# Two adding scatters of a graph and expert layer moved from the loop into the tail

### Which function is being tuned?

```python
def _L0_gnn_ref(x, edge_src, edge_dst, adj_vals, w_nbr, w_own, bias):
    h = x @ w_nbr
    msgs = adj_vals[:, None] * h[edge_src]
    agg = jax.ops.segment_sum(msgs, edge_dst, num_segments=x.shape[0])
    return agg + x @ w_own + bias

def _L0_ffn_ref(x, Wr, br, ln_g, ln_b, W1, b1, W2, b2):
    ...
    logits = xt @ Wr + br
    probs = jax.nn.softmax(logits, axis=-1)
    top_p, top_idx = jax.lax.top_k(probs, TOP_K)
    weights = top_p / top_p.sum(axis=-1, keepdims=True)
    ...
    xe = xn[None, :, :] * ln_g[:, None, :] + ln_b[:, None, :]
    h = jax.nn.gelu(jnp.einsum('end,edh->enh', xe, W1) + b1[:, None, :], approximate=False)
    y = jnp.einsum('enh,ehd->end', h, W2) + b2[:, None, :]
    ...
    out = (weights[:, :, None] * sel).sum(axis=1)

x = x + _L0_gnn_ref(_layernorm(x, axis=-1), src, dst, edge_weight, ...)
x = x + _L0_ffn_ref(_layernorm(x, axis=-1)[None], ...)[0]
```

### Which lines change?

The adds of expert tiles 35 and 37 are left out of the loop's last two steps and issued in the tail: 35 behind that of tile 39, in front of the bucket scatters of node tile 23, and 37 behind that of tile 41, in front of those of node tile 24. Counts of landed adds follow the new order. The results of 35 and 37 are held in the space of two node tiles of `xs` that were stored long before, and the row numbers of every expert tile get a column of their own.

```diff
+    LATE = [FIRST - 7, FIRST - 5]
+    TAIL = [FIRST - 3, LATE[0], FIRST - 2, FIRST - 1, LATE[1]]
+    ADDS = [a for a in range(FIRST - 3) if a not in LATE] + TAIL + list(range(FIRST, MT))
+    def added(a):
+
+        return ADDS.index(a) + 1
...
-        y, y_idx = sb("y", NY * D), sb("y_idx", NY, I32)
+        y, y_idx = sb("y", NY * D), sb("y_idx", MT, I32)
...
+        def outputs_of(a):
+
+            if a in LATE:
+                return xs[:, LATE.index(a) * D:(LATE.index(a) + 1) * D]
+            return y[:, a % NY * D:(a % NY + 1) * D]
...
             def add_rows(a):
                 pool.wait_ge(m_y, a + 1)
-                if a:
-                    pool.wait_ge(m_sum, 16 * a)
+                if added(a) > 1:
+                    pool.wait_ge(m_sum, 16 * (added(a) - 1))
...
-                k = a % NY
                 pool.indirect_dma_start(
-                    out=out, out_offset=bass.IndirectOffsetOnAxis(ap=y_idx[:, k:k + 1], axis=0),
-                    in_=y[:, k * D:(k + 1) * D], in_offset=None, compute_op=ALU.add).then_inc(m_sum, 16)
+                    out=out, out_offset=bass.IndirectOffsetOnAxis(ap=y_idx[:, a:a + 1], axis=0),
+                    in_=outputs_of(a), in_offset=None, compute_op=ALU.add).then_inc(m_sum, 16)
...
-                if a:
+                if a and a - 1 not in LATE:
                     add_rows(a - 1)
...
             gathers(NG - 1, slice(CG // 2, CG))
-            add_rows(FIRST - 3)
+            for a in TAIL[0:2]:
+                add_rows(a)
             to_buckets(NT - 2)
-            add_rows(FIRST - 2)
-            add_rows(FIRST - 1)
+            for a in TAIL[2:]:
+                add_rows(a)
             to_buckets(NT - 1)
-            for a in range(FIRST, SURE):
+            for a in ADDS[ADDS.index(FIRST):SURE]:
                 add_rows(a)
...
-                if a >= NY:
-                    dve.wait_ge(m_sum, 16 * (a - NY + 1))
+                if a in LATE:
+                    dve.wait_ge(x1_out, 16 * (LATE.index(a) + 1))
+                elif a >= NY and a - NY not in LATE:
+                    dve.wait_ge(m_sum, 16 * added(a - NY))
```

More of the change, by code:

```diff
@@ L407, in adds_from @@
                         adds_from(a + 1)
-                    pool.wait_ge(m_sum, 16 * a + 16)
+                    pool.wait_ge(m_sum, 16 * added(a))
                     pool.sem_inc(carried, 1)
@@ L735, in rows_back @@
             def rows_back(a):
-                k, w = a % NY, a % NW
-                at, back = y[:, k * D:(k + 1) * D], xe[:, a % NX * ROW:(a % NX + 1) * ROW]
+                w = a % NW
+                at, back = outputs_of(a), xe[:, a % NX * ROW:(a % NX + 1) * ROW]
                 dve.wait_ge(m_o, a + 1)
-                if a >= NY:
-                    dve.wait_ge(m_sum, 16 * (a - NY + 1))
+                if a in LATE:
+                    dve.wait_ge(x1_out, 16 * (LATE.index(a) + 1))
+                elif a >= NY and a - NY not in LATE:
+                    dve.wait_ge(m_sum, 16 * added(a - NY))
                 dve.tensor_tensor(at, ps_o[:, 0, 0:D], wx[:, w * WX + AT_B2:(w + 1) * WX], ALU.add).then_inc(m_yb, 1)
-                dve.tensor_copy(y_idx[:, k:k + 1], back[:, D:D + 1])
+                dve.tensor_copy(y_idx[:, a:a + 1], back[:, D:D + 1])
                 dve.wait_ge(m_yb, a + 1)
```

### Where does the old version spend its time?

One profiled execution on the slowest core, in us unless ns is written; L12 is line 12 of the kernel. 1 busy time (PEld: TensorE's weight loads), 2 busy tenths in 40 slices (PEclk: granted clock), 3 DMA queues, 4 the chain that ended last, 5 costly groups with the idle time before them and its releaser, 6 DMA issues. The chain is left out here.

```text
span 769.0 us, 15899 instructions
## 1 busy us (share of the span) xinstructions
PE 677.7 (88%) x4820; PEld 639.8 (83%) x4820; DVE 468.7 (61%) x2552; ACT 249.8 (32%) x756; POOL 518.8 (67%) x524
## 2 busy tenths in 40 slices
PE   0475789999999999998998999999899999999993
PEld 0364679899999989998898998989888898899993
DVE  7977657756766576557556655855666475776110
ACT  3841023223423233332224232223323223344341
POOL 7767756777777777777777777777777775322211
PEclk9997679999999999999999999999999999999997
DMA  9869955776677557666756675576667566576641
GB/s 289 289 238 276 401 182 173 240 210 198 202 224 240 167 179 245 222 180 186 241 175 181 232 233 171 180 246 189 173 225 238 168 179 220 141 212 211 182 139 17
DMA packets 59080, 159.47 MB, mean 207 GB/s; under 512 B 10928, under 2 KB 36784, under 8 KB 50928
## 3 DMA queue, kind: packets, MB, share of 16 engines
q1 hardware_dynamic: 29856, 93.17, 35.3%
q0 software_dynamic: 29136, 65.23, 30.9%
HBM read 136.80 MB, written 21.56 MB: 206 GB/s over the span
## 5 line engine op out<-in xcount | busy, mean ns | idle before, releaser
L315 POOL DMA_INDIRECT G<-tab,idx x368 | 353.5, 961 | 113.2 <-issue 110.3
L878 ACT ACTIVATE hid_t<-ps_h,wx 128x128 f32<-128x128 f32 x440 | 125.4, 368 | 340.1 <-PE ps_h L1056 340.1
L991 PE MATMUL ps_agg<-S,G 128*128 128x128 f32 x1568 | 202.4, 288 | 33.3 <-DMA G<-tab,idx 29.2
L991 PEld LDWEIGHTS ps_agg<-S,G 128*128 128x128 f32 x1568 | 193.7, 203 | 38.5 <-DMA G<-tab,idx 33.5
L1056 PE MATMUL ps_h<-xe_t,wx 128*128 128x128 f32 x1760 | 208.9, 277 | 0.3 <-ACT xe_t L866 0.3
L1056 PEld LDWEIGHTS ps_h<-xe_t,wx 128*128 128x128 f32 x1760 | 205.2, 193 | 2.1 <-issue 0.4
L1072 PE MATMUL ps_o<-w_sb,hid_t 128*128 x880 | 199.2, 379 | 0.6 <-issue 0.4
L1072 PEld LDWEIGHTS ps_o<-w_sb,hid_t 128*128 128x128 f32 x880 | 163.0, 190 | 20.9 <-issue 1.0
L371 POOL DMA_INDIRECT out<-y,y_idx x55 | 88.7, 1612 | 82.7 <-DVE y L744 59.3
L509 DVE TENSOR_SCALAR S<-iota_f,rel,wgt_sb 128x128 f32<-128x128 f32 x392 | 124.7, 361 | 0.0
L741 DVE TENSOR_TENSOR y<-ps_o,wx 128x256 f32<-128x256 f32 x55 | 23.3, 424 | 132.3 <-PE ps_o L1072 125.9
(11 more groups left out here) (118 smaller groups left out, 574.3 us busy)
## 6 DMA issues: line engine op xcount, KB each, us to landing
wx<-W1x SPq DMA_DIRECT2D x55, 1158.0 KB, 6.0
w_sb<-W SPq DMA_DIRECT2D x8, 1024.0 KB, 14.2
xe<-buckets SPq DMA_DIRECT2D x55, 129.0 KB, 5.4
G<-tab,idx POOLq DMA_INDIRECT x368
xs<-x SPq DMA_DIRECT2D x5, 640.0 KB, 10.6
tab<-wx SPq DMA_DIRECT2D x5, 640.0 KB, 7.6
out<-xs SPq DMA_DIRECT2D x25, 128.0 KB
buckets<-pad SPq DMA_DIRECT2D x8, 129.0 KB, 17.1
```

The source lines that it names most:

```text
L315: pool.indirect_dma_start(out=to, out_offset=None, in_=rows, in_offset=bass.IndirectOffsetOnAxis(ap=at, axis=0)).then_inc(done, 16)
L878: act.activation(hid_t[:, (k * KH + j) * P:(k * KH + j + 1) * P], ps_h[:, j // 4, j % 4 * P:(j % 4 + 1) * P], ACT.Gelu, bias=wx[:, w * WX ...
L991: last = pe.matmul(ps_agg[:, g % 2, d * P:(d + 1) * P], G[:, s * D + d * P:s * D + (d + 1) * P], S[:, s * P:(s + 1) * P], start=(k == 0 an ...
```

### How fast was the old version?

| what | value |
|---|---|
| median of 3 runs | 772.2 us (771.39 to 776.62) |
| profiled execution, its own time | 770.88 us |
| its span | 769.0 us |
| mean granted TensorE clock | 0.966 |
| busy: PE | 677.7 us (88%) |
| busy: POOL (GpSimd) | 518.8 us (67%) |
| busy: DVE (VectorE) | 468.7 us (61%) |
| busy: ACT (ScalarE) | 249.8 us (32%) |

### What was predicted before the run?

TensorE was taken to run almost without a gap, stopping only for gathered rows where GpSimd, issuing all gathers and scatters in sequence, is late. 772.2 - 0.64 = 771.6 us, range 769.8 to 773.8.

### Did it help?

New time over old: 0.9969, so close to no change.

| what | before | after |
|---|---|---|
| median of 20 runs each | 772.87 us (769.32 to 776.62) | 770.6 us (767.76 to 775.2) |
| profiled execution, its own time | 770.88 us | 770.55 us |
| its span | 769.0 us | 768.8 us |
| mean granted TensorE clock | 0.966 | 0.969 |
| busy: PE / POOL | 677.7 / 518.8 us | 676.4 / 519.3 us |

The ratio after to before is 0.9969, with a 95% interval of 0.9957 to 0.9982. On 772.87 us that is 2.4 us faster (1.4 to 3.3).

A forecast was written before the change was run, and what follows sets the result against it.

The forecast's parts named there:

- An add costs 1.92 us of GpSimd's issue: In the loop, tile 35's add takes 1.62 us plus 0.30 us; without it every later gather goes out 1.92 us sooner.
- The 2.50 us that TensorE waited for group 44 cannot be won: Late in the loop, at 597.27: group 44's gathers are issued ahead of tile 35's add, so this wait stays.
- The whole gain is TensorE's next wait, 0.64 us for group 46: Loop, at 624.25: the 1.92 us from tile 35 cover this wait, so 0.64 us is won.
- the sum: Whole kernel: 772.2 us less the 0.64 us wait for group 46 gives 771.6 us.
- The move of tile 37's add wins nothing: Loop, at 634.67: group 47 waits for nothing, so what tile 37's move frees is worth nothing.
- Both adds fit in GpSimd's idle time in the tail: Tail: 35 goes at about 648.4, 37 at 669.0, both ahead of bucket scatters; 42 slips by about a microsecond.
- The slower way that was feared: Tail: adding scatters land slower, last bucket scatter some 3 us late, about 774 us; slower by over 1% given 0.04.

### Why was the prediction right in direction and too small in size?

**The main cause.** The change makes the kernel 2.4 us faster (ratio 0.9969, 0.9957 to 0.9982) because GpSimd sets the pace of the loop by the time it takes to issue its indirect DMAs, and one add's issue, 1.62 + 0.30 = 1.92 us, no longer stands in front of the last gathers for which TensorE waits, those of edge group 46. With GpSimd held at the two old places by work that moves nothing by DMA, the rest of the change kept, the kernel took 773.0 us against 772.54 us before (ratio 1.0008, 0.9992 to 1.0025), and the gain was gone. So it is the time of the issue, not the traffic of the adds, and not the new buffers or the new order of the adds in the tail.

**An add costs 1.92 us of GpSimd's issue: borne out.** The step from the bucket scatters of node tile 20 to those of 21 went from 26.68 to 24.81 us. With six adds left out in the loop, five of them ahead of the gathers that count, the kernel was 9.0 us faster (ratio 0.9883); 5 x 1.92 is 9.6. The Trainium skill, in "Perfetto Trace Analysis", section "What 'DMA-bound' means", names this kind of limit: the issuing engine's track is solid with DMA instructions, and the time shown there is the making of descriptors, not the moving of data. The trace agrees: in 160 to 645 us of the kernel before GpSimd was never idle for more than 0.3 us at a time, and where TensorE waited for gathers, it started 3.2 to 5.4 us after the issue of the last of them had ended.

**The 2.50 us that TensorE waited for group 44 cannot be won: right as to cause.** Those gathers are issued ahead of the add of tile 35 in both kernels. The wait was 0.96 us in the trace after, 1.91 us with only tile 35's add moved and 1.32 us with only tile 37's moved, so it varies from one execution to the next whether the add of 35 follows or not.

**The whole gain is TensorE's next wait, 0.64 us for group 46: this step failed.** It was the term of the sum that was mis-sized: 0.64 us stood where about 1.9 us belonged. With the add of 35 alone moved the kernel took 0.9975 of the time of the kernel before (0.9955 to 0.9994), 1.9 us less (0.5 to 3.5). The wait of 0.64 us came from one execution, in which TensorE had just lost 1.42 us: behind the 2.50 us of waiting it ran 16 matmuls in 3.47 us, at a granted clock of 0.59, where they took 2.05 us at 1.00. That loss stood in the place of a wait. GpSimd set the distance from group 44 to group 46, 26.98 us, and TensorE spent part of it at 1.2 GHz and only the rest waiting. With only tile 37's add moved, so that the add of 35 was still there, TensorE ran the same stretch at full clock and waited 2.05 us for group 46; 0.64 + 1.42 is 2.06. The ceiling of what the issue can win was therefore about 2 us, and the 1.92 us fit under it. In the trace after TensorE still waits 0.62 us for group 46, so it follows GpSimd in both kernels.

**The move of tile 37's add wins nothing: borne out, within the interval.** With only that add moved the kernel took 771.62 us against 771.55 us (ratio 0.9997, 0.998 to 1.0015). In no trace does TensorE wait for the gathers of groups 47 and 48, which are those behind it.

**Both adds fit in GpSimd's idle time in the tail: right in outcome, not in every time.** The add of 35 was put at 648.4 us and went at 651.94. Some 2.0 us of this is the later start of this execution; another 1.4 us is the landing of the add of 39, which took 6.14 us, not 4.75. The bucket scatter behind it started at 653.82 us, some 0.8 us later than in the kernel before if one allows for the 0.48 us by which this execution is ahead. The add of 37 was put at 669.0 us and went at 669.81, and its scatter started about 0.6 us late by the same allowance. The add of 42 slipped by 2.9 us by that allowance (from 674.16 to 676.54 us on the clock of the two traces), not by one. None of it reached TensorE, which waits for no bucket rows in the tail of either trace, and by 692.38 us the adds are back at the times that VectorE sets. The slower way that was feared, a last bucket scatter 3 us late, did not come.

**The number.** The measured 770.6 us lies in the range of 769.8 to 773.8 us. That range also holds the time of the kernel before, 772.87 us, so the agreement says nothing for the 0.64 us.

**What stays open.** The middle of the measured gain, 2.4 us, is above 1.92 us, though 1.92 us lies in its interval. In the one pair of traces before and after, TensorE reached group 46 2.45 us sooner, counted from the add of tile 34. Of this 1.71 us is GpSimd's issue (41.03 against 39.32 us to the end of group 46's last gather issue). The other 0.74 us is a quicker landing of that gather (5.35 against 4.61 us), which was 4.26 us with the add of 35 in place in another trace, so nothing ties it to the change. With the add of 35 in place TensorE can also drop to the lower clock behind group 46's wait. With only tile 37's add moved it did: it was 12.04 us from there to group 47, against 10.42 us in the kernel before, and nothing behind that waits on GpSimd, so such a loss of 1.6 us would count in full. That this adds to the gain is argued, not shown: with the two places filled by other work TensorE waited 2.76 us for group 46 and lost nothing.

### What carries over to other kernels?

Where an engine that issues DMAs runs back to back for hundreds of microseconds and the busiest engine waits for what it fetches, as here, it sets the pace: what one instruction costs there is read off its own issue time, up to the slack that the waiting engine really has. Read that slack as the wait plus any time that the waiting engine lost at a lower clock in the same stretch, and from more than one execution, since the wait for group 44, which the change does not touch, lay between 0.96 and 2.50 us, nearly as wide a spread as the 1.92 us at stake. Work in such a queue for which nobody waits is moved behind the last transfer that somebody waits for. The add of tile 37 already stood behind that point, and moving it showed no gain (ratio 0.9997).

### What did the runs show of the hardware that was not expected?

- GpSimd's iotas of 392 columns in one plain row took about 0.89 us for two, while one of 392 columns in a pattern of 49 by 8 had taken 0.81 us in the setup of the kernel before. A filling has to be measured in place.
- TensorE's lower clock came behind waits of 2.50 us (3.47 us for 16 matmuls, kernel before) and 2.05 us (3.16 us, only tile 37's add moved), but not behind one of 2.76 us (2.05 us, both places filled).
- An adding scatter let the next one go 4.75 us after its issue had ended in the tail of the kernel before, and in the kernel after 6.14 us passed between the adds of 39 and 35, and 3.11 us behind that of 42.
